# The last stage of a convolution, attention and expert kernel, with four output buffers and the last image in halves

## What was changed

There are four output buffers instead of two. The two new ones lie in the space of the input ring `XS`, which the expert tiles have finished with by then. A combine waits for the store of four images earlier. The last image is loaded in two halves of four tiles (each half of `Y1` and `Y2` a transfer with its own semaphore), scaled, combined and stored in halves. The last stage's loops on SyncE and VectorE are written out.

```diff
+        ring_at = used[0]
         XS = [tiles(cut(SUB * ROW), SUB) for _ in range(RING)]
...
         OT = [tiles(H[p].rearrange("p c s -> p (c s)")[:, 0:POS], TILES) for p in range(2)]
+        OT += [tiles(arena[:, ring_at + k * POS:ring_at + (k + 1) * POS], TILES) for k in range(2)]
...
-        out_st = [sem(f"out_st{i}") for i in range(2)]
+        out_st = [sem(f"out_st{i}") for i in range(Y_RING)]
+        late_in = [sem(f"late_in{i}") for i in range(4)]
+        late_st = sem("late_st")
...
+            for n in range(IMAGES - 1):
+                load_y(n, n % Y_RING)
+            sp.wait_ge(o_ready, IMAGES - Y_RING)
+            for half in range(2):
+                part = slice(half * HALF, (half + 1) * HALF)
+                for buf, first, landed in ((Y1, 0, late_in[half]), (Y2, TOKENS, late_in[2 + half])):
+                    rows = y_dram[first + (IMAGES - 1) * POS:first + IMAGES * POS].rearrange("(p t) c -> p t c", p=P)
+                    sp.dma_start(buf[Y_RING - 1][:, part, :], rows[:, part, :]).then_inc(landed, 16)
             for q in range(Y_RING):
-                load_y(q, q)
-            with sp.Fori(1, IMAGES // Y_RING) as r:
-                for q in range(Y_RING):
-                    load_y(Y_RING * r + q, q)
...
             def store(n):
                 act.wait_ge(o_ready, n + 1)
-                act.dma_start(out[n], OT[n % 2].rearrange("p t c -> p (t c)")).then_inc(out_st[n % 2], 16)
+                act.dma_start(out[n], OT[n % Y_RING].rearrange("p t c -> p (t c)")).then_inc(out_st[n % Y_RING], 16)
+
+            def weigh_late(half):
+                act.wait_ge(late_in[half], 16)
+                for t in range(half * HALF, (half + 1) * HALF):
+                    y, at = Y1[Y_RING - 1][:, t, :], (IMAGES - 1) * TILES + t
+                    last = act_of(y, y, ACT.Copy, scale=wt1[:, at:at + 1])
+                last.then_inc(y1_scaled, 1)
+
+            def store_late(half):
+                act.wait_ge(o_ready, IMAGES + half)
+                a, b = half * HALF * P, (half + 1) * HALF * P
+                act.dma_start(out[IMAGES - 1][:, a:b], OT[Y_RING - 1].rearrange("p t c -> p (t c)")[:, a:b]
+                              ).then_inc(late_st, 16)
 
             weigh_first(0)
             weigh_first(1)
-            for n in range(IMAGES):
-                if n + 2 < IMAGES:
+            for n in range(IMAGES - 1):
+                if n + 2 < IMAGES - 1:
                     weigh_first(n + 2)
+                elif n + 2 == IMAGES - 1:
+                    weigh_late(0)
+                else:
+                    weigh_late(1)
                 store(n)
+            for half in range(2):
+                store_late(half)
...
             def combine(n, r, q):
-                p = q % 2
                 dv.wait_ge(y1_scaled, n + 1)
-                if some(n - 1):
-                    dv.wait_ge(out_st[p], 16 * (r * (Y_RING // 2) + q // 2))
-                v.tensor_tensor(OT[p].rearrange("p t c -> p (t c)"), Y1[q].rearrange("p t c -> p (t c)"), t_of(n),
+                if r:
+                    dv.wait_ge(out_st[q], 16 * r)
+                v.tensor_tensor(OT[q].rearrange("p t c -> p (t c)"), Y1[q].rearrange("p t c -> p (t c)"), t_of(n),
                                 ALU.add).then_inc(o_half, 1)
...
-            for q in range(Y_RING):
-                combine(q, 0, q)
-            with dv.Fori(1, IMAGES // Y_RING) as r:
-                for q in range(Y_RING):
-                    combine(Y_RING * r + q, r, q)
+            for n in range(IMAGES - 1):
+                combine(n, n // Y_RING, n % Y_RING)
+            n, q = IMAGES - 1, Y_RING - 1
+            dv.wait_ge(out_st[q], 16 * (IMAGES // Y_RING - 1))
+            for half in range(2):
+                part = slice(half * HALF, (half + 1) * HALF)
+                a, b = n * POS + half * HALF * P, n * POS + (half + 1) * HALF * P
+                dv.wait_ge(y1_scaled, n + 1 + half)
+                v.tensor_tensor(OT[q][:, part, :].rearrange("p t c -> p (t c)"),
+                                Y1[q][:, part, :].rearrange("p t c -> p (t c)"), t_all[:, a:b], ALU.add
+                                ).then_inc(o_half, 1)
+                dv.wait_ge(late_in[2 + half], 16)
+                dv.wait_ge(o_half, n + 1 + half)
+                for t in range(half * HALF, (half + 1) * HALF):
+                    last = v.scalar_tensor_tensor(OT[q][:, t, :], Y2[q][:, t, :],
+                                                  wt2[:, n * TILES + t:n * TILES + t + 1], OT[q][:, t, :],
+                                                  ALU.mult, ALU.add)
+                last.then_inc(o_ready, 1)
```

More of the change, by code:

```diff
@@ L358, in load_y @@
                              ).then_inc(y2_in[q], 16)
-            for q in range(Y_RING):
-                load_y(q, q)
-            with sp.Fori(1, IMAGES // Y_RING) as r:
-                for q in range(Y_RING):
-                    load_y(Y_RING * r + q, q)
-            for p in range(2):
-                sp.wait_ge(out_st[p], 16 * IMAGES // 2)
+            for n in range(IMAGES - 1):
[6 more added lines that the diff above has]
+                    sp.dma_start(buf[Y_RING - 1][:, part, :], rows[:, part, :]).then_inc(landed, 16)
+            for q in range(Y_RING):
+                sp.wait_ge(out_st[q], 16 * (IMAGES // Y_RING - (q == Y_RING - 1)))
+            sp.wait_ge(late_st, 32)
         @block.tensor
@@ L1317, in combine @@
                 for t in range(TILES):
-                    last = v.scalar_tensor_tensor(OT[p][:, t, :], Y2[q][:, t, :], wt2[:, ds(n * TILES + t, 1)],
-                                                  OT[p][:, t, :], ALU.mult, ALU.add)
+                    last = v.scalar_tensor_tensor(OT[q][:, t, :], Y2[q][:, t, :], wt2[:, ds(n * TILES + t, 1)],
+                                                  OT[q][:, t, :], ALU.mult, ALU.add)
                 last.then_inc(o_ready, 1)
-            for q in range(Y_RING):
-                combine(q, 0, q)
-            with dv.Fori(1, IMAGES // Y_RING) as r:
-                for q in range(Y_RING):
-                    combine(Y_RING * r + q, r, q)
+            for n in range(IMAGES - 1):
[16 more added lines that the diff above has]
+                last.then_inc(o_ready, 1)
         @block.gpsimd
```

## What the kernel has to compute

```python
# x: (16, 128, 32, 32); t: (16, 1024, 128)
x = x + _L0_conv_ref(_gn(x), ...)
t = _to_tokens(x)
t = t + _L1_attn_ref(_ln_t(t), ...)
t = t + _L1_ffn_ref(_ln_t(t), ...)
x = _from_tokens(t, x)
...
# end of _L1_ffn_ref
sel = jnp.take_along_axis(y_tok, top_idx[:, :, None], axis=1)
out = (weights[:, :, None] * sel).sum(axis=1)
```

## The kernel as it stood

| What | us |
|---|---|
| Time, median of 3 runs | 1273.77 |
| Lowest and highest | 1272.01, 1280.4 |
| The profiled execution's own time | 1278.55 |
| Its span (first to last instruction) | 1276.7 |
| First load of the last stage issued, from the span's start | 1197.41 |
| Its last combine ended | 1273.60 |

### Its profile

The page is one execution under the profiler, slowest core; times in us unless marked ns, Lnnn a source line. Parts: engine busy times, 40 slices in busy tenths (PEclk is TensorE's granted clock), DMA queues, the critical chain, the costliest instruction groups (busy, mean ns, idle before and its releaser), DMA issues.

```text
span 1276.7 us, 26740 instructions
## 1 busy us (share of the span) xinstructions
PE 1053.4 (83%) x6730; PEld 917.7 (72%) x6730; DVE 729.1 (57%) x2792; ACT 726.3 (57%) x2141; POOL 660.9 (52%) x612
## 2 busy tenths in 40 slices
PE   4588898988898988997665999999999999999300
PEld 2467777777676776776454999999999999999300
DVE  5357877767777787776442444444444444444377
ACT  1257766666676676666323555555555555555453
POOL 0012566677666676676673555555555555555200
PEclk9999999889999998898756999999999999999755
DMA  6000121122211211011112222222222222222497
GB/s 272 33 34 34 47 66 45 48 68 67 63 59 61 65 65 42 33 35 35 34 62 88 72 70 70 69 73 69 73 66 75 67 72 69 70 69 61 188 351 261
DMA packets 50019, 102.16 MB, mean 80 GB/s; under 512 B 12412, under 2 KB 30854, under 8 KB 49696
## 3 DMA queue, kind: packets, MB, share of 16 engines
q1 hardware_dynamic: 30816, 58.95, 14.4%
q0 software_dynamic: 16832, 34.12, 8.0%
q10 hardware_dynamic: 2304, 8.39, 1.8%
HBM read 57.72 MB, written 44.60 MB: 80 GB/s over the span
## 4 chain that ended last, share of the span: by engine, by line
PE 61%; issue 11%; POOL 8%; DVE 7%; DMA 4%; ACT 4%; DVEq 0%; POOLq 0%; SPq 0%; ACTq 0%
PE psum L372 57%; POOL slots_dram L1377 6%; PE psum L375 4%; ACT arena L652 3%; DMA out_dram<-arena 2%; DMA arena<-y_dram 2%; POOL arena L1338 1%; DVE arena L1024 1%; DVE arena L1053 1%; DVE arena L1318 1%; DVE arena L984 1%; DVE arena L1313 1%; DVE arena L1029 0%; DVE arena L1084 0%; DVE arena L997 0%
## 5 line engine op out<-in xcount | busy, mean ns | idle before, releaser
L372 PE MATMUL psum<-arena 128*128 128x128 f32 (+2 forms) x4264 | 663.5, 307 | 13.4 <-DVE arena L998 8.4
L372 PEld LDWEIGHTS psum<-arena 128*128 128x128 f32 x4264 | 607.3, 196 | 53.7 <-DVE arena L998 11.6
L652 ACT ACTIVATE arena<-psum 128x128 f32<-128x128 f32 (+4 forms) x647 | 273.0, 455 | 411.1 <-PE psum L375 292.5
L1420 POOL DMA_INDIRECT y_dram<-arena x270 | 268.9, 996 | 246.9 <-DVE arena L1292 187.3
L1377 POOL DMA_INDIRECT slots_dram<-xn,pos x256 | 258.5, 1010 | 78.5 <-issue 78.2
L652 ACT ACTIVATE arena<-psum,arena 128x256 f32<-128x256 f32 x540 | 237.8, 475 | 3.9 <-PE psum L372 2.1
L1338 POOL TENSOR_TENSOR arena<-arena,m_half 128x1 f32<-128x1 f32 (+2 forms) x48 | 96.6, 2012 | 126.9 <-DVE arena L972 94.3
L1292 DVE TENSOR_TENSOR arena<-psum,arena 128x256 f32<-128x256 f32 x135 | 57.4, 425 | 156.2 <-PE psum L372 156.2
L1272 DVE COPY arena<-w_all 128x512 f32 x135 | 73.9, 547 | 92.1 <-ACT arena L652 76.4
L375 PE MATMUL psum<-cst,arena 128*128 128x128 f32 x526 | 90.1, 279 | 41.0 <-ACT arena L652 23.8
L372 PE MATMUL psum<-wkc,arena 128*128 128x256 f32 (+1 forms) x512 | 111.8, 352 | 0.0
(11 more groups left out here) (142 smaller groups left out, 980.1 us busy)
## 6 DMA issues: line engine op xcount, KB each, us to landing
arena<-slots_dram SPq DMA_DIRECT2D x135, 132.0 KB, 2.1
arena<-y_dram SPq DMA_DIRECT2D x32, 512.0 KB, 6.0
arena<-in_x SPq DMA_DIRECT2D x16, 512.0 KB, 4.3
t_all<-in_xt SPq DMA_DIRECT2D x16, 512.0 KB
out_dram<-arena ACTq DMA_DIRECT2D x16, 512.0 KB, 5.2
y_dram<-arena POOLq DMA_INDIRECT x270, 2.3
w_all<-in_w SPq DMA_DIRECT2D x2, 2048.0 KB, 13.3
slots_dram<-xn,pos POOLq DMA_INDIRECT x256
```

The lines of the kernel that those rows point to most:

```text
L372: return nc.tensor.matmul(o, lhsT, rhs, start=start, stop=stop)
L652: return nc.scalar.activation(o, i, f, **kw)
L1420: g.indirect_dma_start(y_dram, bass.IndirectOffsetOnAxis(ap=XS[q][:, j, P:P + 1].bitcast(U32), axis=0), YS[q % 2][:, j, :], None, bounds_c ...
```

## Measured

The kernel now needs 1.1% less time.

The changed kernel took 1259.65 us (median of 4 runs, 1256.86 to 1261.96) against 1272.89 (median of 4, 1270.21 to 1280.4): 13.2 us less, a ratio of 0.989 with a 95% interval of 0.9863 to 0.9917. The forecast was 1266.3 us with a range down to 1262.5, so the gain was larger than the range allowed.

What follows compares the result with a forecast made beforehand. Transfers were taken to bound the last stage: 1.9 MB by 1203.5 us, 59.5 us for 22.3 MB, then 5.7 us, ending 8.0 us earlier. Taking 7.5 us off the median 1273.77 gave 1266.3 us, range 1262.5 to 1271.5.

Steps and rivals of the forecast that it cites:

- There the transfers bound the kernel.: After the last expert tile: 25.2 MB of loads and stores, DMA engines 0.92 to 1.00 busy, 330 to 387 GB/s mid-stage.
- It is not worth 12.7 us.: VectorE's 12.7 us wait for the store two images earlier: removing it gains less, since nearly full DMA engines feed the engines.
- The rate of 375 GB/s: Last stage: about 22.3 MB before the last half has landed, at 375 GB/s, take 59.5 us, so landing at 1263.0.
- the stretch that the prediction counted apart: Start of the last stage, from loads starting at 1197.4 us: 1.9 MB are moved by 1203.5 us.
- the 8.0 us that the sum gave: End of the span: 1268.7 instead of 1276.7 us; the gain is 9.9 us at 387 GB/s, 5.6 at 360.
- A gain of over 1% would need over 400 GB/s throughout, which no mixed stretch of the rows has.: Last stage: a gain of over 1%, 12.7 us, needs over 400 GB/s throughout; chance of that gain 0.07.
- The larger gain is at the end.: Last image: VectorE is behind, its combine starts only at 1269.98 us; 12.9 us from landing to end before the change.
- The 5.7 us from the last landing to the end: After the last landing: half a scaling 1.2 us, half an add 0.6, half a multiply-add 1.1, a store 2.8.
- the strongest way to the other side: Four stores in flight take bandwidth from loads, rate stays 330 GB/s, last landing 1271.1 us, a time of about 1274 us.

## Looking back

### Why the prediction was wrong

The main cause of the gain is the removal of a round trip. With two output buffers a combine had to wait until the store of two images earlier had landed; with nothing changed but the number of these buffers, two to four, the last stage fell from 79.3 to 66.9 us, 12.4 of the 13.1 us that the whole change took off it. The kernel's median fell by 10.8 us with them alone. With everything in the change except the two buffers it took 1276.08 us, no less than the 1273.46 of the kernel before. The image period went from 4.70 us, set by combine and store landing, to 3.75, set by the transfers.

The prediction named both places of the gain, the wait for stores and the end of the stage, and the way the time would move. What failed is the size that it gave the first, and the reason for it: the transfers were taken to be nearly at their limit. The steps in turn:

- "There the transfers bound the kernel." Wrong, and the root of the miss. A DMA share of 0.92 to 1.00 was read as nearly full. With the wait removed the same bytes went through at 419 GB/s where 330 to 387 had been moved, at a share of 1.03. At a share of 0.92, 330 GB/s left a fifth of the rate unused. The Trainium skill's "Perfetto Trace Analysis", section "Identifying the Most-Contended Engine", says to judge DMA by HBM utilization instead of occupancy, since 16 DMA engines make occupancy misleading. The trace agrees that the share misleads, but not with the 358 GB/s that the same page takes as 100% of one core's HBM bandwidth: by that mark the 330 GB/s would have read as 92% too, and the 419 measured here are above it.
- "It is not worth 12.7 us." Wrong: with only the buffers added, the stage lost 12.4 us. VectorE waited for a store ahead of 11 of the 16 combines, 12.7 us in all, and stores were the largest item, 27.7%, of the chain of work that set the stage's end. Each late combine also made a late load, since a load waits for a combine. With the buffers alone the last `Y1` had landed 57.6 us into the stage instead of 66.4, so 8.8 of the 12.4 us lie ahead of the last landing.
- The rate of 375 GB/s, "between the early and late rate". This is the mis-sized term. It gave 59.5 us for 22.3 MB; the last half landed 60.0 us into the stage, and 6.1 of them are the stretch that the prediction counted apart. That leaves 53.9 us, which is 414 GB/s for the forecast's 22.3 MB; the trace has 410 GB/s over this stretch. So 5.6 us of gain were missing here; less 0.5 for the end below, they are the 5.1 between the 8.0 us that the sum gave and the 13.1 measured.
- "A gain of over 1% would need over 400 GB/s throughout, which no mixed stretch of the rows has." The arithmetic held, the conclusion did not. The mixed stretches chosen were 16 us and longer and averaged the dips in. The last stage of the kernel before in 40 slices of 2 us (tenths of DMA share, then GB/s) shows it:

```profile
DMA  4999999998997999989998998989996799260615
GB/s 70 422 417 413 419 405 393 382 403 364 310 426 256 409 298 378 386 285 405 304 407 264 339 380 318 380 217 345 413 360 271 200 353 415 101 264 0 264 54 211
```

  From the eleventh slice on, slices of 400 to 426 GB/s stand among slices of 200 to 310, every few us: a ceiling of about 420, and gaps that come back. The changed kernel moved 419 GB/s over 20 us on end. The Trainium skill's "DMA: Bandwidth & Descriptors", section "Where 436 GB/s comes from", puts the ceiling of one core's ports at 435.2 GB/s; the trace agrees, at 419 it is at 96% of that, and before it was at 76 to 89%. The same section says that between HBM and SBUF a limit of about 358 GB/s binds; it did not here, where loads alone ran at up to 422 and loads with stores at 419.
- "The larger gain is at the end." Wrong as to its cause. The 12.9 us from the last landing to the end did fall to 6.2, but more than half of that came because VectorE was less far behind: with four buffers, written-out loops and a whole last image this tail was already 9.15 us. The halves shortened it by 2.9 us more but had the last landing 1.8 us later. In the stage of one execution each they were worth 1.1 us with four buffers and 1.4 with two.
- The 5.7 us from the last landing to the end was close: 6.2 were measured. What the prediction held to be the strongest way to the other side, four stores in flight holding the rate at 330 GB/s, did not occur: loads took 8.9 us to land instead of 6.0 and stores 6.6 instead of 5.2, but at the higher rate more of them overlapped.

### What to carry to other kernels

When a wait for a buffer returns with every iteration, compute the round trip (work plus landing, divided by the number of buffers) and lay it beside the bytes of an iteration over the best rate that any short slice reaches; here 4.70 us stood against 3.75, and the difference over the 11 images that waited, 10.5 us, was most of the gain. The landing time in this sum is not fixed: the stores' median went from 5.2 us to 6.6 as the stage got faster. Don't take a high DMA share for full use: look at GB/s in slices shorter than an iteration, and where dips repeat, look for the wait that returns with them, here one for a buffer. Where the stretch ahead of the change wanders from run to run, compare the stage by itself and not only the total.

### What the runs showed that had not been expected

Loads and stores together ran as fast as the fastest slices of loads alone: 419 GB/s in the mixed steady state of the changed kernel, 422 in the fastest 2 us of the kernel before ahead of its first store. Loads took longer to land while everything was faster (8.9 us against 6.0), so time to landing says little of the rate.

Little is left to gain behind the transfers: over 20 us of the steady state VectorE was busy for 18.3, and where it set the pace alone its combines came 3.4 us apart, against the transfers' 3.75.

Writing out two loops, which starts each load about 0.15 us earlier beside the store, came with a last stage longer by 4.4 us with two output buffers and by 0.4 with four, in one execution each. The rows suggest that with two buffers the earlier load goes ahead of the store that everything waits for; no run changed the order alone.

The last stage began between 1188.1 and 1200.9 us in the seven profiled executions, with the same work ahead of it. That is as large as the gain under study. The first 700 us of the earliest and of the latest (busy us of each engine with its instructions, granted clock, DMA share, GB/s) show where it arises:

```profile
0.00:700.00 700.00, 560.93 (x3366) 454.33 (x3367) 467.45 (x2004) 414.10 (x1370) 399.19 (x350) 0.90 0.19 63
0.00:700.00 700.00, 561.46 (x3275) 452.56 (x3276) 461.66 (x1988) 407.83 (x1354) 393.37 (x343) 0.90 0.18 61
```

The one is 91 matmuls ahead. From 700 us on both get through about 7 a us at a granted clock of 1.00, so these are 13 us, the whole difference of 12.8. Why the first 700 us went differently was not traced further.
